# Cross-attention and channel mix: normalized x transposed on TensorE in place of a second, feature-major load with rank-one mean products

## The diff under test

The feature-major x, the natural copy of the first weight, the row products of mean and bias and the small transposes for them go. x is loaded by token alone, each batch dense in memory; it is normalized by token (VectorE, one tile on ScalarE), transposed on TensorE, split into a high half (ScalarE) and a low half (VectorE), and projected in three passes; the bias comes in with the ReLU. Key projections become plain f32 products. The channel key is in three passes for all four batches. The columns (bias, mu) arrive with the transposed keys. The first norm's exponent no longer takes the inverse deviation. All lists of operations are newly ordered, batch order 0, 2, 1, 3, with new bank assignments, and work of several kinds moves between VectorE, ScalarE and GpSimd; GpSimd keeps the powers, three weight low halves, six mix low halves and two residual tiles.

```diff
-PLAIN_K, PLAIN_R = (0, 2, 3), ()
-SPLIT_NORM = (0, 2)
+NCOL = 3 * C
+
+
+SPLIT_X, SPLIT_K, SPLIT_R, SPLIT_V = (0, 1, 2, 3), (0, 1, 2, 3), (0, 1, 2, 3), (0, 1, 2, 3)
...
-    x_tok = dram("x_tok", [P, T, D])
-    x_feat = dram("x_feat", [NB, P, C, L])
+    x_tok = dram("x_tok", [NB, P, TB, D])
     y_tok = dram("y_tok", [K, NB, D])
-    y_feat = dram("y_feat", [P, C, NB * K])
+    y_feat = dram("y_feat", [P, C * NB * K + NCOL])
     w_in = dram("w_in", [4, P, C, D])
-    columns = dram("columns", [P, 3, C])
-    w_rows = dram("w_rows", [P, C, D])
     mask = dram("mask", [1, NB * K], U8)
-    out = dram("out", [P, T, D], kind="ExternalOutput")
+    out = dram("out", [NB, P, TB, D], kind="ExternalOutput")
...
-            sp.dma_start(w[:, XP], w_in[XP]).then_inc(w_loaded[XP], 16)
-            sp.dma_start(xT[:, 0], x_feat[0]).then_inc(xT_loaded[0], 16)
-            sp.dma_start(x[:, tiles(0)], x_tok[:, tiles(0)]).then_inc(x_loaded[0], 16)
-            sp.dma_start(w_nat[:, :, :], w_rows).then_inc(w_nat_loaded, 16)
-            sp.dma_start(yT[:, :, :], y_feat).then_inc(yT_loaded, 16)
-            sp.dma_start(xT[:, 1], x_feat[1]).then_inc(xT_loaded[1], 16)
-            sp.dma_start(x[:, tiles(1)], x_tok[:, tiles(1)]).then_inc(x_loaded[1], 16)
-            sp.dma_start(xT[:, 2], x_feat[2]).then_inc(xT_loaded[2], 16)
-            sp.dma_start(x[:, tiles(2)], x_tok[:, tiles(2)]).then_inc(x_loaded[2], 16)
+            sp.dma_start(x[:, tiles(0)], x_tok[0]).then_inc(x0_loaded, 16)
+            sp.dma_start(w[:, XP], w_in[XP]).then_inc(wx_loaded, 16)
+            sp.dma_start(yT_cols[:, :], y_feat).then_inc(yT_loaded, 16)
+            sp.dma_start(x[:, tiles(1)], x_tok[1]).then_inc(x1_loaded, 16)
+            sp.dma_start(x[:, tiles(2)], x_tok[2]).then_inc(x2_loaded, 16)
             sp.dma_start(y[:, :, :], y_tok).then_inc(y_loaded, 16)
-            sp.dma_start(xT[:, 3], x_feat[3]).then_inc(xT_loaded[3], 16)
-            sp.dma_start(x[:, tiles(3)], x_tok[:, tiles(3)]).then_inc(x_loaded[3], 16)
-            sp.dma_start(w[:, WK], w_in[WK]).then_inc(w_loaded[WK], 16)
-            sp.dma_start(w[:, WR], w_in[WR]).then_inc(w_loaded[WR], 16)
-            sp.dma_start(w[:, WV], w_in[WV]).then_inc(w_loaded[WV], 16)
-            for b in range(NB - 1):
-                sp.wait_ge(out_ready[b], TB)
-                sp.dma_start(out[:, tiles(b)], gated[:, tiles(b)]).then_inc(stored, 16)
-            for t in range(T - TB, T):
-                sp.wait_ge(out_ready[NB - 1], t - (T - TB) + 1)
-                sp.dma_start(out[:, t], gated[:, t]).then_inc(stored, 16)
-            sp.wait_ge(stored, 16 * (NB - 1 + TB))
+            sp.dma_start(x[:, tiles(3)], x_tok[3]).then_inc(x3_loaded, 16)
+            sp.dma_start(w[:, WK], w_in[WK]).then_inc(wk_loaded, 16)
+            sp.dma_start(w[:, WR], w_in[WR]).then_inc(wr_loaded, 16)
+            sp.dma_start(w[:, WV], w_in[WV]).then_inc(wv_loaded, 16)
+            sp.wait_ge(out_ready_dve, 3)
...
+            def invert_std1(b):
+                q = tiles(b)
+                return pool.tensor_tensor(rstd1[:, q], ve1[:, q], neg_half[:, :], ALU.pow)
+
+            def invert_std2(b):
+                q = tiles(b)
+                return pool.tensor_tensor(rstd2[:, q], ve2[:, q], neg_half[:, :], ALU.pow)
+
+            def weight_low(m):
+                return pool.tensor_tensor(w_lo[:, m], w[:, m], w_hi[:, m].bitcast(F32), ALU.subtract)
+
+            def mix_low(b, i):
+                return pool.tensor_tensor(mix_lo[i][:, b], mix[i][:, b], mix_hi[i][:, b].bitcast(F32), ALU.subtract)
+
+            def residual2(b, t):
+                g = TB * b + t
+                return pool.tensor_tensor(gated[:, g, :], th[:, g, :], x1[:, g, :], ALU.add)
+
...
+                return act.activation(w_hi[:, m], w[:, m], ACT.Copy)
+
+            def norm1(b, t):
+                g = TB * b + t
+                return act.activation(xn1[:, g, :], x[:, g, :], ACT.Identity, scale=rstd1[:, g:g + 1], bias=shift1[:, g:g + 1])
+
+            def norm2(b, t):
+                g = TB * b + t
+                return act.activation(xn2[:, g, :], x1[:, g, :], ACT.Identity, scale=rstd2[:, g:g + 1], bias=shift2[:, g:g + 1])
+
+            def xT_high(b):
+                return act.activation(xT_hi[:, b], by_chunk(xT_bank[b]), ACT.Copy)
+
+            def relu_x(b, e):
+                return act.activation(xp[:, e, b * L:(b + 1) * L], by_chunk(u_bank[b])[:, e], ACT.Relu,
+                                      bias=cols[:, BIAS, e:e + 1])
+
+            def exponential(b, t):
...
+            def exponential(b, t):
+                g = TB * b + t
+                return act.activation(prob[:, g, :], sc_bank[b][:, t * K:(t + 1) * K], ACT.Exp,
+                                      bias=neg_max[:, g:g + 1], accum_out=prob_sum[:, g:g + 1])
...
+            def relu_x(b, e):
+                return dve.tensor_scalar(xp[:, e, b * L:(b + 1) * L], by_chunk(u_bank[b])[:, e], cols[:, BIAS, e:e + 1], 0.0,
+                                         ALU.add, ALU.max)
...
+            def xT_low(b):
+                return dve.tensor_tensor(xT_lo[:, b], by_chunk(xT_bank[b]), xT_hi[:, b].bitcast(F32), ALU.subtract)
...
+            def norm1(b, t):
+                g = TB * b + t
+                return dve.tensor_scalar(xn1[:, g, :], x[:, g, :], mv1[:, g, 0:1], rstd1[:, g:g + 1], ALU.subtract, ALU.mult)
...
-            def parts3(o, st_hi, st_lo, mv_hi, mv_lo, chunks=C):
-
-                for c in range(chunks):
+            def passes(o, st_hi, st_lo, mv_hi, mv_lo):
+                for c in range(C):
                     pe.matmul(o, st_hi(c), mv_hi(c), start=(c == 0), stop=False)
                     pe.matmul(o, st_hi(c), mv_lo(c), start=False, stop=False)
-                    i = pe.matmul(o, st_lo(c), mv_hi(c), start=False, stop=(c == chunks - 1))
+                    i = pe.matmul(o, st_lo(c), mv_hi(c), start=False, stop=(c == C - 1))
                 return i
 
-            def transpose_wb():
-                pe.wait_ge(ident_ready, 2)
-                pe.wait_ge(wb_parts_ready, 1)
+            def project_keys(e):
+                for c in range(C):
+                    i = pe.matmul(yp_bank[e][:, 0:NB * K], w[:, XP, c, e * P:(e + 1) * P], yT[:, c], start=(c == 0), stop=(c == C - 1))
+                return i
+
+            def turn_x(b, t):
+                for c in range(C):
+                    i = pe.transpose(by_chunk(xT_bank[b])[:, c, t * P:(t + 1) * P], xn1[:, TB * b + t, c * P:(c + 1) * P], ident[:, :])
+                return i
+
+            def project_x(b):
                 for e in range(C):
-                    i = pe.transpose(wb_bank[0:PAD, e * P:(e + 1) * P], wb_parts[:, e, :], ident[:, :])
-                i.then_inc(wbT_done, 1)
-
-            def transpose_ms(b):
-                pe.wait_ge(ms_parts_ready, b + 1)
-                if b:
-                    pe.wait_ge(*(wb_rows_ready, 1) if b == 1 else (ms_rows_ready[b - 2], 1))
+                    o, q = by_chunk(u_bank[b])[:, e], slice(e * P, (e + 1) * P)
+                    if b in SPLIT_X:
+                        i = passes(o, lambda c: w_hi[:, XP, c, q], lambda c: w_lo[:, XP, c, q],
+                                   lambda c: xT_hi[:, b, c], lambda c: xT_lo[:, b, c])
+                    else:
+                        for c in range(C):
+                            i = pe.matmul(o, w[:, XP, c, q], xT[:, b, c], start=(c == 0), stop=(c == C - 1))
+                return i
+
...
+                    if b in SPLIT_K:
+                        i = passes(o, lambda c: w_hi[:, WK, c, q], lambda c: w_lo[:, WK, c, q],
+                                   lambda c: mix_hi[K_][:, b, c], lambda c: mix_lo[K_][:, b, c])
+                    else:
                         for c in range(C):
                             i = pe.matmul(o, w[:, WK, c, q], mix[K_][:, b, c], start=(c == 0), stop=(c == C - 1))
-                    else:
...
+                    if b in SPLIT_R:
+                        i = passes(o, lambda c: mix_hi[R_][:, b, c, q], lambda c: mix_lo[R_][:, b, c, q],
+                                   lambda c: w_hi[:, WR, c], lambda c: w_lo[:, WR, c])
...
+            def channel_kv(b, t):
+                o, q = kv_bank[b][t][:, 0:D], slice(t * P, (t + 1) * P)
+                if b in SPLIT_V:
+                    return passes(o, lambda c: k_hi[:, b, c, q], lambda c: k_lo[:, b, c, q],
+                                  lambda c: w_hi[:, WV, c], lambda c: w_lo[:, WV, c])
+                for c in range(C):
+                    i = pe.matmul(o, k_act[:, b, c, q], w[:, WV, c], start=(c == 0), stop=(c == C - 1))
...
+            pe.wait_ge(mask_ready, 1)
+            pe.wait_ge(ones_ready, 1)
+            mask_scores(0)
+            pe.wait_ge(wx_loaded, 16)
+            pe.wait_ge(yT_loaded, 16)
+            project_keys(1).then_inc(yp_done, 1)
+            pe.wait_ge(xn1_ready_dve, 1)
+            turn_x(0, 1).then_inc(xT_done, 1)
```

(212 more changed lines are left out.)

1112 lines of the change are left out of this document (505 added, 607 removed).

## The program it belongs to

```python
def _L0_xattn_ref(x, y, y_mask, W, b):
    x_proj = jax.nn.relu(jnp.einsum('bxd,ed->bxe', x, W) + b)
    y_proj = jax.nn.relu(jnp.einsum('byd,ed->bye', y, W) + b)
    scores = jnp.einsum('bxd,byd->bxy', x_proj, y_proj)
    scores = jnp.where(y_mask[:, None, :], -jnp.inf, scores)
    att = jax.nn.softmax(scores, axis=-1)
    return jnp.einsum('bxy,byd->bxd', att, y)

def _reference_tuple_inner(x, W_r, W_k, W_v, mu_r, mu_k):
    x_prev = jnp.concatenate([jnp.zeros((B, 1, C), x.dtype), x[:, :-1, :]], axis=1)
    xr = mu_r * x + (1.0 - mu_r) * x_prev
    xk = mu_k * x + (1.0 - mu_k) * x_prev
    r = jax.nn.sigmoid(jnp.einsum('btc,dc->btd', xr, W_r))
    k = jnp.einsum('btc,dc->btd', xk, W_k)
    k_act = jnp.square(jax.nn.relu(k))
    return r * jnp.einsum('btc,dc->btd', k_act, W_v)

x = x + _L0_xattn_ref(_layernorm(x), ctx, mask, W, b)      # x: 32 x 256 x 256, ctx: 32 x 77 x 256
x = x + _reference_tuple_inner(_layernorm(x), W_r, W_k, W_v, mu_r, mu_k)
```

## The kernel as it stood

| | before |
|---|---|
| time, median of 3 runs | 68.02 us (67.49 to 68.26) |
| span of the profiled execution, slowest core (6) | 65.1 us |
| spans of the 8 cores | 59.7 to 65.1 us |
| mean granted TensorE clock, core 6 | 0.897 |
| mean granted TensorE clock, the other cores | 0.933 to 0.968 |
| busy PE / DVE / ACT / POOL, core 6 | 53.1 / 42.1 / 30.3 / 31.3 us |
| DMA packets, bytes, core 6 | 2895, 5.17 MB |
| HBM read, core 6 | 4.04 MB |

### Profiler output for the unedited kernel

The page is one execution under the profiler, slowest core; times in us unless marked ns, Lnnn a source line. Parts: engine busy times, 40 slices in busy tenths (PEclk is TensorE's granted clock), DMA queues, the critical chain, the costliest instruction groups (busy, mean ns, idle before and its releaser), DMA issues.

```text
span 65.1 us, 1301 instructions; the slowest of 8 cores (59.7 to 65.1 us)
## 1 busy us (share of the span) xinstructions
PE 53.1 (82%) x303; PEld 43.9 (67%) x304; DVE 42.1 (65%) x121; ACT 30.3 (47%) x76; POOL 31.3 (48%) x51
## 2 busy tenths in 40 slices
PE   0999914999589999998999999997979999994000
PEld 0334904988378899685896789995859899983000
DVE  2320337033888389999849918989695999998400
ACT  0912073346115365036959907965929569600000
POOL 4959248904329887562200770887910525207000
PEclk9999998569999999999655579999999999999955
DMA  0678889899960000000000000000000000044491
GB/s 0 174 244 117 244 227 110 160 351 266 341 237 20 10 0 5 0 0 5 0 0 0 0 0 0 10 0 5 0 0 0 0 0 0 0 161 161 154 152 26
DMA packets 2895, 5.17 MB, mean 80 GB/s; under 512 B 379, under 2 KB 635, under 8 KB 2888
## 3 DMA queue, kind: packets, MB, share of 16 engines
q1 hardware_dynamic: 2824, 5.09, 30.3%
q0 software_dynamic: 64, 0.00, 0.1%
HBM read 4.04 MB, written 1.05 MB: 78 GB/s over the span
## 4 chain that ended last, share of the span: by engine, by line
PE 46%; DMA 17%; DVE 9%; issue 8%; SPq 6%; POOL 4%; DVEq 2%; ACT 1%; POOLq 0%; ACTq 0%
DMA x<-x_tok 17%; PE bank L825 11%; PE bank L778 7%; PE bank L711 5%; PE bank L713 4%; PE bank L712 4%; PE bank L794 4%; PE bank L808 3%; PE bank L741 3%; POOL rstd L254 3%; DVE xn L556 2%; DVE x L535 2%; PE bank L776 1%; DVEq L58 1%; PE bank L786 1%
## 5 line engine op out<-in xcount | busy, mean ns | idle before, releaser
L270 POOL TENSOR_TENSOR mix_r_lo<-mix_r,mix_r_hi 128x512 fp32r<-128x512 f32 x3 | 3.8, 1275 | 10.2 <-ACT mix_r_hi L387 5.4
L485 DVE BATCH_NORM_STATS2 bn<-x 128x6 f32<-128x256 f32 x8 | 3.0, 418 | 7.2 <-DMA x<-x_tok 7.1
L825 PE MATMUL bank<-mix_k,w 128*128 128x256 f32 x24 | 7.2, 464 | 0.1
L825 PEld LDWEIGHTS bank<-mix_k,w 128*128 128x128 f32 x24 | 5.5, 237 | 1.3 <-issue 0.4
L778 PE MATMUL bank<-yp,xp 128*128 128x77 f32 x32 | 6.2, 323 | 0.0
L869 PE MATMUL bank<-zeros 128*128 128x512 bf16 x10 | 4.4, 626 | 1.7 <-POOL zeros L211 1.7
L236 POOL TENSOR_TENSOR mv<-ve,half 128x2 f32<-128x2 f32 x4 | 3.0, 739 | 4.6 <-DVE ve L496 4.6
L778 PEld LDWEIGHTS bank<-yp,xp 128*128 128x128 f32 x32 | 4.9, 218 | 0.4
L382 ACT ACTIVATE mix_k<-bank,cols 128x256 f32<-128x256 f32 x8 | 3.4, 471 | 3.2 <-PE bank L808 3.2
L225 POOL TENSOR_TENSOR xT_lo<-xT,xT_hi 128x512 fp32r<-128x512 f32 x3 | 3.8, 1270 | 2.1 <-DVE ve L496 2.1
L276 POOL TENSOR_TENSOR k_lo<-k_act,k_hi 128x512 fp32r<-128x512 f32 x3 | 3.9, 1297 | 1.9 <-DVE k_act L580 1.9
(11 more groups left out here) (110 smaller groups left out, 149.5 us busy)
## 6 DMA issues: line engine op xcount, KB each, us to landing
w<-w_in SPq DMA_DIRECT2D x4, 256.0 KB, 10.3
xT<-x_feat SPq DMA_DIRECT2D x4, 256.0 KB, 9.2
x<-x_tok SPq DMA_DIRECT2D x4, 256.0 KB, 10.7
out<-xp SPq DMA_DIRECT2D x3, 256.0 KB, 3.5
yT<-y_feat SPq DMA_DIRECT2D x1, 308.0 KB, 7.0
y<-y_tok SPq DMA_DIRECT2D x1, 308.0 KB
w_nat<-w_rows SPq DMA_DIRECT2D x1, 256.0 KB, 6.0
out<-xp SPq DMA_DIRECT2D x2, 128.0 KB, 3.5
```

What stands on the lines that cost most here:

```text
L825: i = pe.matmul(o, w[:, WK, c, q], mix[K_][:, b, c], start=(c == 0), stop=(c == C - 1))
```

## Timing with the edit

Run time went down by 7.8%.

| | before | after |
|---|---|---|
| time, median | 67.72 us (67.45 to 68.26, 6 runs) | 62.36 us (61.91 to 63.3, 6 runs) |
| ratio of the times | | 0.922, 95% interval 0.914 to 0.930 |
| spans of the 8 cores | 59.7 to 65.1 us | 58.7 to 60.4 us |
| mean granted clock of the cores | 0.897 to 0.968 | 0.879 to 0.942 |
| slowest core: busy PE / DVE / ACT / POOL | 53.1 / 42.1 / 30.3 / 31.3 us | 49.4 / 44.4 / 31.2 / 20.4 us |

In some executions the cores of one die run slower at a lower clock, whatever the kernel; ratios with an interval, and those called like for like, leave such executions out.

The account below looks back on a forecast made before the run. Several limits in turn: TensorE idle early awaiting keys, TensorE and VectorE both full late. TensorE's end moving 57.5 to 55 and VectorE's 58.9 to 58.5 gave about 1.7 us off 68.02: 66.3 us, range 63.2 to 69.0.

Parts of the forecast that it names:

- the cost of the loads by bytes and places alone: Loads at the start: 1.25 MB of about 4 MB removed, transposed keys fifth in the queue, x landing at 4.5 us.
- VectorE's end: End of the kernel: VectorE's last work was to move only from 58.9 to 58.5 us.
- the early chain: Kernel start: x lands at 4.5 us, statistics and power end at 7.1, first product at about 10.6 us.
- TensorE's dead time from 8 to 12 us: Start of a slow core: TensorE idle because its order of work needs the transposed keys, fifth in the load queue.
- the burden on VectorE: VectorE: about 8 us added, some 5 us given back; 42 us of work and 6 us of gaps left at 10.6.
- 3 us more work: Behind the first residual, where VectorE is fullest: about 3 of its added microseconds were to fall there.
- GpSimd's lighter load: GpSimd was to lose about 10 of its 31 us; VectorE may run a little quicker beside it, unsized.
- the clock: TensorE after the first product: 1.6 us counted as lost to a low clock, beside 38.5 us of work.
- TensorE's 3 us: TensorE's work over the kernel: removed products and transposes against 16 added transposes leave it about 3 us lighter.

## Review

### Why the forecast gain of 1.7 us was 5.4 us

The main cause of the measured gain is the dense layout of x and of the output in memory, which the prediction gave no term. In the old kernel, with x and the output laid out dense and nothing rewritten, the time was 63.06 us instead of 67.00, ratio 0.933 (0.922 to 0.945, from two executions), against 0.922 (0.914 to 0.930) for the whole change. In the new kernel, with only x's rows laid 8 KB apart again (strided) in place of each batch dense, it was 65.18 us, ratio 0.972: the rewriting without dense x gained 1.8 us. That this is close to the 1.7 us forecast is luck, for it was made of 0.8 us at the start and 1.8 us at the end of the kernel, less 1.25 us lost between them, and not of the forecast's terms.

The shorter list of loads is the second condition. With the old list put back into the new kernel (1.31 MB more, x third in place of first, the keys fifth in place of third), nothing else changed, the kernel took 66.39 us beside 67.00 us of the old one. The old engine work with that list and the same dense layouts took 63.06 us, so under the old list the rewriting costs 3.3 us. It needs x early, and the shorter list gives it that. What the rewriting and its list add together on top of the layouts is 0.922 against 0.933, about 0.7 us, and the two intervals overlap.

Where the gain lies: a core's first residual of attention started at 25.95 us before and at 22.6 us after (medians of the 8 cores). With the old list in the new kernel it started at 27.0 us, with x strided at 25.15 us, and in the old kernel with x dense at 22.9 us. These effects do not add up: each takes away what the others would have won.

Point by point. The forecast was a sum on one core (4): TensorE's end was to move from 57.5 to 55 us and VectorE's from 58.9 to 58.5, and the time followed between the two. The span of that core fell by 4.4 us: VectorE's last operation ended at 59.1 us before and at 56.7 after, 2.4 us earlier, and what follows it to the end of the span shrank from 4.1 to 2.1 us. The steps that failed are the cost of the loads by bytes and places alone, VectorE's end, and the tail that had no term.

**Missed: the layout had no term.** The prediction counted bytes and queue places and let a dense x cost what a strided one does. In the new kernel the cores moved 231 to 253 GB/s from 2 to 10 us with x dense and 147 to 224 with x strided; on core 4 it was 237 against 134 from 2 to 4 us, and 279 against 154 from 8 to 10. In the old kernel x dense alone was worth 2.2 to 3.3 us. A sign of it stood in the kernel before: from 6 to 8 us core 4's DMA engines were busy 0.89 of the time and moved 132 GB/s, and from 12 to 14 us busy 1.03 and moved 357; with x dense the stretch from 6 to 8 us moved 263 GB/s at the same 0.89. The sign is not sure in every stretch: from 4 to 6 us it was 0.78 and 83 GB/s, and with x dense still 0.71 and 107. The Trainium skill, "DMA: Bandwidth & Descriptors", section "Latency and other measured facts", reports copies whose rows lie a large power of two apart as slower and advises laying tiles out contiguously; its figures are for row distances from 512 KiB up, these runs show the loss with rows of 2 KB at 8 KB. Whether it is the same mechanism no run here shows.

**Missed: the tail had no term.** From the start of the last closing residual to the end of the span took 4.3 us before and 2.55 after, a gain of 1.75 us. In the old kernel x dense took it to 3.7 us and the dense output on top to 3.0 us. In the new kernel with the output strided again the tail was 2.7 us, so there the layout of the output hardly matters; what made the rest of the difference, the order of the batches or another part of the rewriting, was not separated.

**Right in the main: the early chain.** The first three-pass product was put at about 10.6 us and started at 11.1 to 12.7 us, somewhat later; x was put at 4.5 us and its statistics started at 3.7 to 4.5 us. TensorE's dead time from 8 to 12 us was rightly read as a wait for the keys, and it went. It stood on four of the eight cores (busy 0 to 0.46 us of 4), while the other four were busy 1.66 to 2.21 us. The prediction worked on core 4, whose span of 63.2 us is the median and not the slowest. The median first residual moved by 3.35 us, that of the slowest core by 2.4 us (25.8 to 23.4), and the latest of all by 4.3 us (27.7 to 23.4).

**Wrong in size: the burden on VectorE.** From 10.6 us on 42 us of work and 6 us of gaps were put on it, with its end at 58.5 us on core 4. It was busy 40.7 us and stood still for 5.5, and ended at 56.7 us, while TensorE ended near 55.4 us, where 55 was forecast. 3 us more work was put behind the first residual. In a window of 32.6 us from there, at full clock, VectorE was busy 30.4 us in the new kernel (its output strided) and 29.5 us in the old one with dense layouts: 0.9 us more. And the part from first to last residual took 32.1 us on cores that kept the clock, the same as the shortest of before. VectorE's total did rise, 42.1 to 44.4 us on the slowest cores, where a net 3 us was estimated. One reason is GpSimd's lighter load: a second normalization took 679 ns on average before, with single ones up to 1,296 ns, and 401 ns after. The prediction named that and gave it no size.

**Missed on the other side: the clock.** 1.6 us was set aside for it in the whole kernel. After the change all eight cores of the profiled execution fell to 1.2 GHz for some 6 to 10 us in the middle, where before one core in eight did, and their middle part took 33.7 to 34.8 us. TensorE stood still for 1.5 us just ahead. With six products of zeros put into that pause five cores kept 2.4 GHz, their middle part took 32.1 us, and the kernel 61.37 us. So the pause brings the fall on, on most cores, and costs 1.6 us or more on each that falls (1.95 us by the medians, 34.05 and 32.1). It is not the whole of it: three cores still fell with the pause filled, and the one core of before fell without a pause over 0.25 us. The Trainium skill, "TensorE: Matmul & The Clock Gate", section "What's actually happening", calls the low clock the default that activity lifts; the five cores that kept 2.4 GHz once the pause was filled agree, and no run here shows why a core without a pause fell.

The pause itself is made longer by two engines in each other's way: a product on 128x2 elements on VectorE lasted 1.13 us, until GpSimd's 1.26 us operation ended, where alone it takes 0.15 us. The Trainium skill, "SBUF — State Buffer", section "SBUF: two separate sides", says that a VectorE operation with two inputs in SBUF and a GpSimd operation that reads SBUF share one pair of ports by an exclusive lock held for a whole instruction; the trace agrees. In the old kernel normalizations that ran beside such an operation of GpSimd lasted 1.15 and 1.30 us and the others 0.4; that this is the same lock is argued from the times only.

**Right but of little weight: TensorE's 3 us.** Its busy time fell from 53.1 to 49.4 us on the slowest cores. That this alone does not make the time is shown by the run with the old loads: the same lighter TensorE, 1% of gain.

What stays open: how much of the 4.4 us by which the old list delays the first residual is bytes and how much order was not separated, and neither was why strided rows are slow. The share of the layouts in the old kernel rests on few executions (two for 0.933, and 0.951 to 0.967 with x dense alone).

### What to carry to other kernels

Read the DMA share and the GB/s of a stretch together: engines that are busy while little moves, beside other stretches that move two or three times as much, are a hint at slow packets. Where the order of the tensor in memory is free, laying each tile dense is the first thing to try, ahead of any rewriting: it is a small edit, and here it brought most of the gain. Cost a change by the slowest core and by its parts (to the first result, the body, the tail), each with a term of its own. Test a layout in the old kernel too, or its gain is put down to the rewriting. Look at what GpSimd runs beside a small operation on VectorE that TensorE waits for, and at any pause of TensorE as a possible fall of its clock.

### What the runs showed of the hardware

- Rows of 2 KB at a distance of 8 KB, loaded by all 8 cores at once among other loads: 147 to 224 GB/s per core from 2 to 10 us, where dense rows gave 231 to 253. On core 4 single stretches of 2 us gave 134 and 154 against 237 and 279.
- A pause of 1.5 us in TensorE, begun at 25.6 to 26.6 us, was followed by a clock of 0.50 from 27.1 to 29.3 us on, on all eight cores of after. This is not always so: in the new kernel with its output strided one core with the same pause kept 1.00, and its middle part took 32.1 us. One core of before fell to 0.50 without a pause over 0.25 us.
- A VectorE operation on 128x2 elements took 148 ns alone and up to 1,245 ns beside a GpSimd operation (core 7 of after).
